# Four-block sandwich kernel: reordered delta-rule scan, wide ternary weight preparation, and rope weights prepared one stage earlier

## Chip, cores and metric

One NeuronCore of a Trainium2 chip runs the whole kernel. The metric is device time in microseconds (us) of one execution; the median of the runs is what counts. The engines are called PE (TensorE, matrix multiplies), DVE (VectorE), ACT (ScalarE), POOL (GpSimd) and SP (SyncE, which only issues DMAs here).

## What is computed

The input x has 8 sequences of 512 tokens with 512 features. Four blocks follow each other, each wrapped in two layer norms and a residual:

```python
x = x + layernorm(delta_attention(layernorm(x)))   # gated delta rule, 6 heads of 64
x = x + layernorm(ternary_ffn(layernorm(x)))       # ternary weights, relu squared, rms norm
x = x + layernorm(rope_attention(layernorm(x)))    # causal, 16 heads of 32
x = x + layernorm(fp4_ffn(layernorm(x)))           # fp4 weights, SwiGLU
```

In the first block q, k and v are projections of 384 features each, followed by a causal convolution over 4 tokens and a silu; then, for each head, a recurrence runs over the tokens:

```python
S = S * exp(g_t)
u = b_t * (v_t - k_t @ S)
S = S + outer(k_t, u)
o_t = (q_t * scale) @ S
```

The output is normalised per head, gated with the silu of another projection and projected back to 512 features. In the second block each group of 64 weights is turned into -1, 0 or +1 times the group's mean magnitude, on the chip, before the block starts.

## The kernel before

`sandwich` runs the blocks one after the other: `delta_attention` (names da_), `ternary_ffn` (tf_, its weight preparation tq_), `rope_attention` (ra_, its preparation rq_) and `fp4_ffn` (fp_). Inside each block every engine has its own program, written out by hand, and semaphore counters hold them together: `wait(eng, ev["x"], i, k)` makes an engine wait until event x of sequence i has happened k times. Every engine works its list in order, so the place of a call in an engine's `trip` is its place in that engine's queue. There is no scheduler.

The delta stage has one trip for each of the 8 sequences (`each_pair`: trip 0 alone, trips 1 to 4 as a hardware loop of pairs, 5 to 7 unrolled). A sequence is worked as a scan over four chunks of 128 tokens. The trip of sequence i does four things at once: it inverts the small triangular systems of sequence i (spread_rows L655, small_inverses L1233 to L1242, then doubling levels L665 to L704 that fill the matrices X and XO); it projects and convolves the next sequence, `nxt` (project L568 to L570, nine column blocks; first_tap on ACT L892, convolve on DVE L1171); it finishes the previous sequence, `prv` (output norm L1142, gate, output projection, layer norm L275 and residual L281); and it runs the scan of sequence i, the loop over chunks c at the end of the trip.

In that loop PE does, for chunk c: state_products (L722: keys and queries times the state S, 6 products 128x128 each against a block-diagonal state), differences (L621 and L622: the cumulated decays of all token pairs for `nxt`, from the decay rows rg that POOL makes in L1042; ACT turns them into exponentials E), solve (L732 and L735: X times the right side), products (L632: key-key and query-key blocks of `nxt`), the new state (L743), the output (L748) and turn_values (L639, L642: transposes of v and k of `nxt`). Beside it DVE does right_side (L1269 and L1271: rhs), lower_blocks (L1209 into NL), decay_q (L1274, t2), decay_state (L1279), new_state (L1287), output (L1293), attention_blocks (L1209 into AT), vn (L1225) and kd (L1229). The output products wait for t2, which L1293 adds to them afterwards. After the last chunk PE waits for vn and kd, then turns the normalised input of the sequence after `nxt` (transposes L219, sixteen of them), and the next trip's spread_rows begins.

At the head of a trip DVE runs small_inverses, then cut_lo (L231, the low halves of the turned input, xT_lo, which the first projection waits for), the norms' sums, and scale_output (L1142). Before the loop over chunks DVE runs the last convolutions and coefficients, then post_apply (L275 and L281 of `prv`) and front (L169 and on: the layer norm's statistics two sequences ahead), key_decay, and only then right_side of chunk 0. ACT makes the decays eg, er and et (L916 to L918) after its last activation (L897). POOL does place L1054, roots L1066, gated L1071, late_blocks L1062, key_norms L1075 and decay_rows L1042.

The ternary preparation handles 32 tiles of 128x512 with two buffers: ACT makes magnitudes and signs (L1479, L1480), PE sums the groups (L1489), DVE makes scale, keep and mag (L1496, L1499, L1504), and POOL multiplies mag by the sign into the weights (L1469). ACT waits for POOL of two tiles earlier. The rope preparation stands as a block of its own between the second and third stage: SP loads the weights and constants, DVE scales them (L1806, L1807), ACT rounds them to the high half, and DVE makes the low halves (L1810, L1811). DVE first waits for all constants.

## Time and profile before

| what | us |
|---|---|
| median of 3 runs | 3931.2 (3930.75 to 3951.88) |
| the profiled execution | 3944.44 |
| its span, first to last instruction | 3942.4 |
| delta stage, begin and 8 trips | 31 to 1457 |
| ternary preparation | 1457 to 1541 |
| ternary stage | 1541 to 2073 |
| rope preparation | 2073 to 2107 |
| rope stage | 2107 to 3195 |
| fp4 stage | 3195 to 3942 |

The profile is that of one execution; its own time is 13.2 us above the median of the runs. A timeline row gives start, duration, engine, line, operation, output and inputs, the shape and the number of instructions merged, and in square brackets how long the engine stood idle ahead of it and what released it. A windows row gives the busy time of each engine in a stretch, with the granted clock of TensorE as a share of full speed. Instructions of one engine overlap a little at their ends, and a matmul's duration includes its pipeline.

### The profile page before, as it was taken

What the parts mean: (1) busy time and instruction counts of PE and PEld (TensorE: products, weight loads), DVE (VectorE), ACT (ScalarE), POOL (GpSimd) and SP (SyncE); (2) the same over time, 40 slices, a digit from 0 to 9 for tenths busy, and PEclk for the clock granted to TensorE, in tenths of its full rate; (3) what the DMA queues carried; (4) which work ended last, traced back from release to release, by engine and by line L of the source; (5) the groups of instructions that cost most, each with busy time, mean ns of one, the idle gap of its engine ahead of it and who ended that gap; (6) DMA issues with size and microseconds to landing.
All of it is one profiled execution on the core that took longest, in us unless ns stands there. A gap on an engine that the chain in (4) does not pass through costs nothing. (4 is left out here: it accounts for less than half of the span.)

```text
span 3942.4 us, 71784 instructions
## 1 busy us (share of the span) xinstructions
PE 3214.7 (82%) x28992; PEld 1884.8 (48%) x28992; DVE 2150.2 (55%) x4235; ACT 1105.9 (28%) x2096; POOL 960.5 (24%) x772
## 2 busy tenths in 40 slices
PE   4889788897988744999984877877787769999998
PEld 2676666666776731444432333333343324444443
DVE  5444645546554336888885566566656565333232
ACT  3123121232322114333332332233233322111121
POOL 0011211112111114777771111111111123111111
PEclk9889898998999655999997888988898879999999
DMA  2000000000000023000001000000000032000000
GB/s 86 7 12 2 33 31 6 33 2 33 23 2 22 13 73 119 1 0 0 0 1 62 1 1 1 1 1 1 1 1 1 1 76 57 11 21 11 11 11 22
DMA packets 40859, 78.10 MB, mean 20 GB/s; under 512 B 4104, under 2 KB 8968, under 8 KB 40584
## 3 DMA queue, kind: packets, MB, share of 16 engines
q1 hardware_dynamic: 40584, 74.06, 5.8%
q8 instruction: 218, 3.57, 0.4%
q14 instruction: 57, 0.47, 0.0%
HBM read 57.27 MB, written 16.78 MB: 19 GB/s over the span
## 5 line engine op out<-in xcount | busy, mean ns | idle before, releaser
L2159 DVE TENSOR_REDUCE ra_mx<-ra_s 128x1 f32<-128x128 f32 (+3 forms) x512 | 227.4, 485 | 108.2 <-PE ra_s L1928 102.6
L2542 DVE SCALAR_TENSOR_TENSOR fp_h<-fp_up,fp_silu 128x512 f32<-128x512 f32 x88 | 60.9, 692 | 396.1 <-issue 196.6
L1171 DVE SCALAR_TENSOR_TENSOR da_acc<-da_b,da_taps,da_acc 128x511 f32<-128x511 f32 (+2 forms) x216 | 161.6, 748 | 146.6 <-ACT da_acc L892 141.5
L2066 ACT ACTIVATE ra_prob<-ra_t 128x512 f32<-128x512 f32 (+3 forms) x512 | 196.7, 439 | 157.3 <-PE ra_t L1953 153.3
L2498 POOL TENSOR_TENSOR fp_h_lo<-fp_h,fp_h_hi 128x512 f16<-128x512 f32 x88 | 108.0, 1228 | 516.7 <-ACT fp_h_hi L2474 516.7
L1535 PE MATMUL tf_y<-tf_w,tf_h_hi 128*128 128x512 bf16 x512 | 194.7, 380 | 25.1 <-DVE tf_h_lo L1656 25.1
L1925 PE MATMUL ra_s<-ra_kT,ra_qT 64*128 64x128 f16 (+3 forms) x512 | 94.0, 363 | 136.2 <-DVE ra_mx L2159 126.3
L1611 POOL TENSOR_TENSOR tf_sq<-tf_h 128x512 f32<-128x512 f32 x120 | 177.8, 1482 | 80.7 <-DVE tf_h L1651 79.6
L1556 PE MATMUL tf_z<-tf_xT_hi,tf_w 128*128 128x512 f16 x512 | 195.2, 381 | 1.4 <-DVE tf_xT_lo L231 1.4
L1557 PE MATMUL tf_z<-tf_xT_lo,tf_w 128*128 128x512 f16 x512 | 195.1, 381 | 0.0
L1536 PE MATMUL tf_y<-tf_w,tf_h_lo 128*128 128x512 bf16 x512 | 194.0, 379 | 0.0
L1651 DVE TENSOR_TENSOR tf_h<-tf_relu 128x512 f32<-128x512 f32 x128 | 138.1, 1079 | 57.6 <-ACT tf_relu L1584 52.2
L1966 PE MATMUL ra_at<-ra_prob,ra_val 128*32 128x512 f32 (+3 forms) x1024 | 168.0, 475 | 0.0
L1969 PE MATMUL ra_den<-ra_prob,ra_tally 128*32 128x512 f32 (+3 forms) x1024 | 167.9, 475 | 0.0
L1616 POOL TENSOR_TENSOR tf_total<-tf_total,tf_sq 128x512 f32<-128x512 f32 x120 | 164.7, 1373 | 9.4
L1884 PE MATMUL ra_t<-ra_w_hi,ra_xT_hi 128*128 128x512 f16 x384 | 146.7, 382 | 15.9 <-issue 14.5
L1584 ACT ACTIVATE tf_relu<-tf_z 128x512 f32<-128x512 f32 x128 | 76.4, 597 | 290.8 <-PE tf_z L1557 276.9
L2423 PE MATMUL fp_gate<-fp_xT_hi,fp_w_hi 128*128 128x512 f16 x352 | 135.3, 384 | 19.4 <-ACT fp_silu L2470 15.0
L2097 POOL TENSOR_TENSOR ra_prob<-ra_prob,ra_table 128x256 f32<-128x256 f32 x64 | 60.8, 950 | 366.4 <-DVE ra_prob L2134 366.4
L1885 PE MATMUL ra_t<-ra_w_lo,ra_xT_hi 128*128 128x512 f16 x384 | 146.5, 382 | 0.0
L1886 PE MATMUL ra_t<-ra_w_hi,ra_xT_lo 128*128 128x512 f16 x384 | 146.5, 382 | 0.0
L692 PE MATMUL da_b<-da_X,da_PB 64*64 64x32 f32 x2304 | 145.5, 226 | 0.1
(373 smaller groups left out, 8320.4 us busy)
## 6 DMA issues: line engine op xcount, KB each, us to landing
fp_words<-fp_words SPq DMA_DIRECT2D x33, 256.0 KB
da_x_in<-x SPq DMA_DIRECT2D x8, 1024.0 KB, 5.3
da_x_res<-x SPq DMA_DIRECT2D x8, 1024.0 KB, 5.2
mixed<-da_x_res SPq DMA_DIRECT2D x8, 1024.0 KB, 4.3
io_x<-mixed SPq DMA_DIRECT2D x8, 1024.0 KB, 13.2
out<-io_x SPq DMA_DIRECT2D x8, 1024.0 KB, 4.3
fp_scl<-fp_scales SPq DMA_DIRECT2D x33, 128.0 KB
tq_stage<-W_fc_T SPq DMA_DIRECT2D x16, 256.0 KB, 6.9
```

Source lines behind the costliest of these rows:

```text
L1171: dve.scalar_tensor_tensor(out=ac, in0=B[bank][:, 0:T - back], scalar=taps[:, n, TAPS - 1 - back:TAPS - back], in1=ac, op0=ALU.mult, op1=A ...
L1535: pe.matmul(y_ps[t][:, :], hh[:, n % 2, tok], w2[:, n, :], start=(n == 0), stop=False)
L1536: mm = pe.matmul(y_ps[t][:, :], hl[:, n % 2, tok], w2[:, n, :], start=False, stop=(n == HC0 - 1))
L1556: pe.matmul(z_ps[n % 2][:, :], w1[:, k, hid], ln.hi[:, k, :], start=(k == 0), stop=False)
L1557: mm = pe.matmul(z_ps[n % 2][:, :], w1[:, k, hid], ln.lo[:, k, :], start=False, stop=(k == KC - 1))
L1611: pool.tensor_tensor(total[:, :] if n == 0 else sq[:, :], h[:, n % 2, :], h[:, n % 2, :], ALU.mult).then_inc(ev["sq_ready"].sem, 1)
L1616: pool.tensor_tensor(total[:, :], total[:, :], sq[:, :], ALU.add).then_inc(ev["total_ready"].sem, 1)
L1884: pe.matmul(out, lh(k), rh(k), start=(k == 0), stop=False)
L1966: pe.matmul(at_ps[a_ * HD:(a_ + 1) * HD, k * P:T], val[:, k, 2 * j + e, :], wedge(j, e, k), start=(k == 0), stop=(k == TT - 1))
L1969: mm = pe.matmul(den_ps[b * HD:(b + 1) * HD, k * P:T], tally[:, g, :], wedge(j, e, k), start=(g == 0 and k == 0), stop=(g == QUADS - 1 and ...
L2066: act.activation(wedge(j, e, k), t_ps[step(j, k, e) % RING][:, k * P:T], ACT.Exp, scale=SCORE_SCALE).then_inc(ev["exp_done"].sem, 1)
L2159: dve.reduce_max(mx[:, j % 2, t, e:e + 1], s_ps[e][:, 0:(t + 1) * P], AX).then_inc(ev["mx_ready"].sem, 1)
```

## The change

The delta stage is rewritten inside its trips; the mathematics stays. The state S is kept without its zero blocks (128x192 in place of 128x384), so that state_products becomes 12 products with 64 contraction rows and 64 columns each, one for each head and kind, alternately on the two halves of the partitions. differences sums 384 columns in one product with fixed weights in place of three of 128 each. products is cut into first_products (two head pairs) ahead of solve and last_products behind it; turn_values moves ahead of solve, and differences of chunk c+1 moves behind the outputs of chunk c. The output products no longer wait for t2, since right_side now makes both decayed terms ahead of solve. The norm's sixteen transposes are cut into four groups, the first of which waits for nothing, the others for vn, kd and AT. On DVE, cut_lo comes ahead of small_inverses, front moves from the end of the trip to behind the first convolution, post_apply is cut into post_normalise (behind the norms of the keys) and post_add (inside chunk 0), and attention_blocks comes behind vn and kd. late_blocks moves from POOL to ACT, decays(0) on ACT moves ahead of the last activation, and on POOL roots comes ahead of place and decay_rows(0) ahead of key_norms.

The ternary preparation now takes 16 tiles of 128x1024 with three buffers, and DVE does the last multiplication. The rope weights are loaded during the ternary stage, and ACT and DVE cut them into halves inside its first trip, after hidden blocks 5 to 12; the rope preparation as a stage of its own is gone, and its constants are loaded while the rope stage already runs.

PE's trip:

```diff
             def trip(i, par, first, last, ahead):
                 nxt, prv = at(i, 1), at(i, -1)
-                if not last:
-                    ln.transposes(pe, nxt)
+                for k, free in enumerate((None, "vn_ready", "kd_ready", "at_ready")):
+                    if free:
+                        wait(pe, ev[free], i)
+                    if not last:
+                        ln.transposes(pe, nxt, range(k, k + 1))
                 spread_rows(i)
...
+                    wait(pe, ev["conv"], nxt, 3 * 8)
+                    differences(nxt, 0)
                     cumulate(nxt)
                     wait(pe, ev["ex_ready"], nxt)
-                    wait(pe, ev["conv"], nxt)
-                    wait(pe, ev["qkv_ready"], nxt)
                 for c in range(TT):
                     state_products(i, c, par)
                     if not last:
-                        differences(nxt, c)
+                        if c == 0:
+                            wait(pe, ev["conv"], nxt)
+                        first_products(nxt, c, 1 - par)
+                        if c == 0:
+                            wait(pe, ev["qkv_ready"], nxt)
+                        turn_values(nxt, c, 1 - par)
                     solve(i, c)
                     if not last:
-                        products(nxt, c, 1 - par)
+                        last_products(nxt, c, 1 - par)
                     outputs(i, c)
-                    if not last:
-                        turn_values(nxt, c, 1 - par)
+                    if not last and c + 1 < TT:
+                        differences(nxt, c + 1)
```

PE's differences:

```diff
                 for p in range(2):
-                    for u in range(NG):
-                        pe.matmul(B[p][:, toks(u)], rg[:, 2 * u + p, :], tri, start=True, stop=False)
-                        mm = pe.matmul(B[p][:, toks(u)], ident16[:, :], future[:, :], start=False, stop=True)
+                    pe.matmul(B[p][:, 0:NG * P], ident16[:, :], future[:, :].unsqueeze(1).broadcast_to([P, NG, P]), start=True, stop=False)
+                    pe.matmul(B[p][:, 0:NG * P], strict, rg[:, p:GH:2, :], start=False, stop=True).then_inc(ev["diff_ready"].sem, 1)
```

ACT's trip:

```diff
                     activate(nxt, 7, other)
+                    decays(nxt, 0)
+                    decay_sums(nxt, other)
                     activate(nxt, 8, other)
-                    decay_sums(nxt, other)
```

POOL's trip:

```diff
             def trip(i, par, first, last, ahead):
                 if not last:
-                    key_norms(nxt)
                     wait(pool, ev["g_ready"], nxt)
                     decay_rows(nxt, 0)
+                    key_norms(nxt)
```

DVE's trip:

```diff
             def trip(i, par, first, last, ahead):
-                small_inverses(i)
-                if not last:
-                    ln.cut_lo(dve, nxt)
                 if not first:
                     square_sum(prv, TT - 1)
                     output_scales(prv, other)
-                clear_state(i)
-                if not last:
-                    convolve(nxt, 0, 0)
+                if not last:
+                    ln.cut_lo(dve, nxt)
+                small_inverses(i)
                 if not first:
                     scale_output(prv)
+                clear_state(i)
+                if not last:
+                    convolve(nxt, 0, 0)
+                if ahead:
+                    front(at(i, 2))
...
                     key_query_norms(nxt)
-                    convolve(nxt, 8, 1)
+                if not first:
+                    post_normalise(prv)
+                if not last:
+                    convolve(nxt, 8, 5)
                     coefficients(nxt, other, chain)
-                if not first:
-                    post_apply(prv)
-                if ahead:
-                    front(at(i, 2))
```

DVE in the ternary preparation:

```diff
                     dve.wait_ge(keep_ready, n + 1)
-                    if n >= 2:
-                        dve.wait_ge(tern_ready, n - 1)
                     dve.tensor_tensor(mag[:, b, :], keep[:, b, :], scale[:, b, :], ALU.mult).then_inc(mag_ready, 1)
+                    dve.wait_ge(mag_ready, n + 1)
+                    dve.wait_ge(sign_ready, n + 1)
+                    dve.tensor_tensor(dst(n), mag[:, b, :], w_sign[:, b, :], ALU.mult).then_inc(tern_ready, 1)
```

The new class of the rope weights, and its call by DVE in the ternary stage:

```diff
+    def cut_lo(self, dve, k):
+        dve.wait_ge(self.hi_ready, 2 * (k + 1))
+        dve.scalar_tensor_tensor(out=self.w_lo[:, k, :], in0=self.raw[:, k, 0:ROPE_COLS], scalar=self.scale[:, k:k + 1],
+                                 in1=self.w_hi[:, k, :], op0=ALU.mult, op1=ALU.subtract).then_inc(self.lo_ready, 1)
...
+                    if first and n in LO_AT:
+                        rope_w.cut_lo(dve, LO_AT.index(n))
```

PE's list before, in a trip of the delta stage, from chunk 0's output to chunk 1's solve (AT are the attention blocks, qk the turned queries and keys, E is waited for by its counter):

```order
L743 MATMUL da_recur<-da_t,da_kd 64x64 x5
L748 MATMUL da_qs<-da_t,da_AT 128x64 [waits da_t2_ready]
L748 MATMUL da_qs<-da_t,da_AT 128x64 x5
L639 MATMUL da_b<-const_ident,da_v 128x128 [waits da_e_ready]
...
L642 MATMUL da_b<-const_ident,da_qk 128x128 x3
...
L722 MATMUL da_recur<-da_S,da_qk 128x128 [waits da_o_ready,da_s_ready]
...
L722 MATMUL da_qs<-da_S,da_qk 128x128 x3
L621 MATMUL da_b<-da_mats,da_rg 128x128 [waits da_kd_ready,da_vn_ready,da_rg_ready]
L622 MATMUL da_b<-da_future,const_ident 128x128
...
L732 MATMUL da_recur<-da_rhs,da_X 64x64 [waits da_rhs_ready,da_xo_ready,da_xl_ready]
```

And the same stretch of PE's list now:

```order
L753 MATMUL da_recur<-da_decayed,da_kd 64x64 x5
L757 MATMUL da_qs<-da_decayed,da_AT 128x64 x6
L623 MATMUL da_b<-da_future,const_ident 128x384 [waits da_kd_ready,da_vn_ready,da_rg_ready]
L624 MATMUL da_b<-da_rg,da_mats 128x384
...
L731 MATMUL da_recur<-da_S,da_qk 128x64 [waits da_o_ready,da_s_ready]
L731 MATMUL da_qs<-da_S,da_qk 128x64
...
L631 MATMUL da_b<-da_qk 128x256 [waits da_at_ready,da_nl_ready]
...
L647 MATMUL da_b<-const_ident,da_v 128x128 [waits da_e_ready]
...
L650 MATMUL da_b<-const_ident,da_qk 128x128 x3
L742 MATMUL da_recur<-da_rhs,da_X 64x64 [waits da_rhs_ready,da_xo_ready,da_xl_ready]
```

The outputs' wait for t2 is gone; differences now stands directly behind the outputs and waits there for vn and kd, which DVE makes only after the outputs; the products and the transposes of v and k stand between state_products and solve, where differences stood.

DVE's list before, from the last convolution of a trip to chunk 0's right side (po is the output norm of the previous sequence, ln the input norm two sequences ahead):

```order
L1195 RECIPROCAL da_cj<-da_den 128x24 [waits da_dve_small]
...
L275 TENSOR_SCALAR da_ln_x<-da_ln_x,da_po_mv,da_po_rs 128x512 [waits da_po_rs,da_dve_small]
L275 TENSOR_SCALAR da_ln_x<-da_ln_x,da_po_mv,da_po_rs 128x512 x3
...
L281 TENSOR_TENSOR da_x_res<-da_x_res,da_ln_x 128x512 [waits da_po_y_read,da_res_loaded]
...
L169 BN_STATS da_ln_stats<-da_x_in 128x6 [waits da_x_loaded]
...
L1202 TENSOR_TENSOR da_kdc<-da_er,da_cj 128x24 [waits da_ex_ready,da_ln_chain]
L1269 TENSOR_TENSOR da_t<-da_recur,da_eg 128x384 [waits da_ks_ready,da_dve_small]
L1271 TENSOR_TENSOR da_rhs<-da_vn,da_t 128x384 [waits da_t1_ready]
```

And now:

```order
L1191 TENSOR_SCALAR da_norms<-da_qs 128x48 [waits da_ss_done]
L275 TENSOR_SCALAR da_ln_x<-da_ln_x,da_po_mv,da_po_rs 128x512 [waits da_po_rs]
L275 TENSOR_SCALAR da_ln_x<-da_ln_x,da_po_mv,da_po_rs 128x512 x3
...
L1186 SCALAR_TENSOR_TENSOR da_acc<-da_b,da_taps,da_acc 128x511 [waits da_tap0]
...
L1210 RECIPROCAL da_cj<-da_den 128x24 [waits da_dve_small]
...
L1291 TENSOR_TENSOR da_decayed<-da_recur,da_eg 128x6x64 [waits da_ks_ready,da_dve_small]
L1291 TENSOR_TENSOR da_decayed<-da_qs,da_eg 128x6x64
L1295 TENSOR_TENSOR da_rhs<-da_vn,da_decayed 128x384 [waits da_t1_ready]
```

The residual's addition and the statistics have left this place, and the normalisation stands ahead of the last convolution.

DVE's list before, at the head of a trip (X and step are the small inverses, xT_lo the low halves of the turned input):

```order
L1240 TENSOR_TENSOR da_step<-da_b,da_X 128x24 [waits da_x8_step]
L1242 TENSOR_TENSOR da_X<-da_X,da_step 128x24 [waits da_x8_step]
...
L231 TENSOR_TENSOR da_xT_lo<-da_b,da_xT_hi 128x512 [waits da_ln_hi]
...
L1131 TENSOR_REDUCE da_ms<-da_sq 128x6 [waits da_osq_ready]
...
L1137 TENSOR_SCALAR da_under<-da_under 128x24 [waits da_under_ready]
```

And now:

```order
L1143 TENSOR_REDUCE da_ms<-da_sq 128x6 [waits da_osq_ready]
...
L1149 TENSOR_SCALAR da_under<-da_under 128x24 [waits da_under_ready]
...
L231 TENSOR_TENSOR da_xT_lo<-da_recur,da_xT_hi 128x512 [waits da_ln_hi]
...
L231 TENSOR_TENSOR da_xT_lo<-da_b,da_xT_hi 128x512 [waits da_ln_hi]
...
L1254 SCALAR_TENSOR_TENSOR da_X<-da_b,da_cols 128x24x7 [waits da_nlb_ready]
...
L1261 TENSOR_TENSOR da_step<-da_b,da_X 128x144 [waits da_x8_step]
```

The low halves now come ahead of the small inverses.

## Rows read from the trace of the kernel before

**Rows 1.** Windows: busy time by engine, clock and DMA, for three stretches of the span.

```profile
150.00:1457.00 1307.00, 1083.78 (x15148) 872.90 (x15148) 646.01 (x1508) 311.35 (x564) 220.68 (x169) 0.86 0.05 18
1457.00:1541.00 84.00, 19.40 (x32) 3.30 (x32) 58.25 (x96) 36.69 (x64) 37.09 (x35) 0.50 0.58 200
2076.00:2108.00 32.00, 0.00 (x0) 0.00 (x0) 15.11 (x18) 7.68 (x8) 3.24 (x8) 0.50 0.49 180
```

**Rows 2.** Waits of PE, 150 to 1457: released by, total us, times, longest.

```profile
PE da_qs L748 <- DVE da_t L1274: 53.5, 28, 2.4
...
PE da_b L568 <- DVE da_xT_lo L231: 32.4, 7, 4.7
```

**Rows 3.** Timeline of DVE at the head of the trip that starts at 641.

```profile
644.86 2.48 DVE L231 TENSOR_TENSOR da_xT_lo<-da_b,da_xT_hi 128x512 f16<-128x512 f32 x4
...
654.45 3.57 DVE L1142 TENSOR_TENSOR da_o<-da_o,da_rn 128x384 f32<-128x384 f32 x4
```

**Rows 4.** Timeline of PE in that trip's loop over chunks.

```profile
735.54 1.64 PE L722 MATMUL da_recur<-da_S,da_qk 128*128 128x128 f32 x6 [4.58 <-ACT da_et L918]
...
744.15 0.88 PE L732 MATMUL da_recur<-da_rhs,da_X 64*64 64x64 f32 x12 [3.52 <-DVE da_rhs L1271]
...
773.54 1.61 PE L632 MATMUL da_b<-da_qk 64*128 64x128 f32 x24
...
777.42 1.55 PE L748 MATMUL da_qs<-da_t,da_AT 128*128 128x64 f32 x12 [1.78 <-DVE da_t L1274]
...
779.71 0.91 PE L722 MATMUL da_recur<-da_S,da_qk 128*128 128x128 f32 x6
...
782.19 0.46 PE L621 MATMUL da_b<-da_mats,da_rg 128*128 128x128 f32 x2 [0.91 <-DVE da_kd L1229]
...
784.30 0.91 PE L732 MATMUL da_recur<-da_rhs,da_X 64*64 64x64 f32 x12
...
796.13 3.65 PE L219 MATMUL da_b<-const_ident,da_ln_x 128*128 128x128 f32 x16 [2.15 <-DVE da_kd L1229]
799.71 4.51 PE L655 MATMUL da_b<-da_NL,da_pick 32*32 32x168 f32 x155
```

**Rows 5.** Timeline of DVE ahead of chunk 0 and in it, same trip.

```profile
733.76 3.17 DVE L275 TENSOR_SCALAR da_ln_x<-da_ln_x,da_po_mv,da_po_rs 128x512 f32<-128x512 f32 x4
...
739.25 2.46 DVE L169 BATCH_NORM_STATS2 da_ln_stats<-da_x_in 128x6 f32<-128x512 f32 x4
...
754.64 0.55 DVE L1225 TENSOR_TENSOR da_vn<-da_b,da_nk 128x384 f32<-128x384 f32 x1
```

**Rows 6.** Windows of chunk 2 of that trip and of its end.

```profile
771.90:784.30 12.40, 9.64 (x109) 8.66 (x108) 7.94 (x23) 1.47 (x3) 2.25 (x2) 1.00 0.00 0
784.30:796.10 11.80, 7.31 (x68) 6.61 (x67) 5.14 (x16) 0.98 (x2) 0.82 (x1) 0.74 0.01 2
```

**Rows 7.** Timeline in the ternary preparation: POOL's multiplication and DVE's.

```profile
1494.54 1.15 POOL L1469 TENSOR_TENSOR tf_w<-tq_mag,tq_w_sign 128x512 bf16<-128x512 bf16 x1 [1.08 <-DVE tq_mag L1504]
...
1496.35 0.43 DVE L1504 TENSOR_TENSOR tq_mag<-tq_keep,tq_scale 128x512 bf16<-128x512 bf16 x1
```

**Rows 8.** Timeline of DVE from the ternary stage's end to the rope stage's start.

```profile
2070.00 2.50 DVE L281 TENSOR_TENSOR io_x<-io_x,tf_po_tmp 128x512 f32<-128x512 f32 x4
2092.39 1.02 DVE L1806 TENSOR_SCALAR rq_wf<-rq_stage,rq_rms_w 128x1536 f32<-128x1536 f32 x1 [19.89 <-DMA ra_tally<-den_mats]
...
2097.45 1.75 DVE L1810 TENSOR_TENSOR ra_w_lo<-rq_wf,ra_w_hi 128x1536 f16<-128x1536 f32 x1
...
2107.12 2.47 DVE L169 BATCH_NORM_STATS2 ra_ln_stats<-io_x 128x6 f32<-128x512 f32 x4 [0.50 <-PEq L1752]
```

**Rows 9.** POOL's key norms, same trip; line L275 over all trips, ns min/median/max; table loads.

```profile
730.13 4.22 POOL L1075 TENSOR_TENSOR da_nk<-da_norms,da_root 128x24 f32<-128x24 f32 x1 [6.53 <-DVE da_norms L1176]
L275 DVE TENSOR_SCALAR da_ln_x<-da_ln_x,da_po_mv,da_po_rs x32: 533/544/1795, 396.4 to 1448.6; 128x512 f32<-128x512 f32 x32
733.55 1.28 ACT L916 ACT_TABLE_LOAD   x1
```

More of the change, by code:

```diff
@@ L628, in products, with last_products @@
                     wait(pe, ev["at_ready"], i, c)
-                for first, other in ((2, GC), (4, 0)):
-                    for u in range(NG):
-                        for p in range(2):
-                            mm = pe.matmul(B[first + p][:, toks(u)], qk[par][rows(p), GC + u, toks(c)], qk[par][rows(p), other + u, toks(c)],
-                                           start=True, stop=True)
-                mm.then_inc(ev["kk_ready"].sem, 1)
+                products(i, c, par, range(2))
+            def last_products(i, c, par):
+                products(i, c, par, range(2, NG))
             def turn_values(i, c, par):
@@ L941, in cut_corner_p, with late_blocks @@
                 act.activation(PB[LATE, g, :, :], eights(B[XY_AT[g]])[LATE], ACT.Copy).then_inc(ev["pi_ready"].sem, 1)
+            def late_blocks(i, g):
+                if g == 0:
+                    wait(act, ev["x_ready"], i)
+                act.activation(XO[LATE, group(g), :], X[LATE, group(g), :], ACT.Copy).then_inc(ev["xl_ready"].sem, 1)
             def cut_corner_x(i, g):
@@ L1005, in trip @@
                     cut_corner_p(i, g_)
+                for g_ in range(GROUPS):
+                    late_blocks(i, g_)
                 if not first:
@@ L1081, in trip @@
                 if not first:
-                    roots(prv)
                     gated(prv, 1 - par)
-                for g_ in range(GROUPS):
-                    late_blocks(i, g_)
-                wait(pool, ev["xl_ready"], i)
+                if ahead:
+                    ln.rstd(pool, at(i, 2))
                 if not first:
@@ L1523, in ternary_ffn, with _ @@
         block = running.enter_context(nc.Block())
+        @block.sync
+        def _(sp):
+            rope_w.load(sp)
         @block.tensor
```

398 lines of the change are left out of this document (214 added, 184 removed).

## Prediction, before the changed kernel ran

> **What bounds the kernel now.** I read the windows by stage first. In the delta stage PE is busy 1083.8 of 1307 us, DVE 646, ACT 311 and POOL 221, at a mean granted clock of 0.86 [rows 1]: PE is the engine to follow, and 223 us are its idle time. Both preparations are the contrary: PE does next to nothing there (19.4 of 84 us, and 0 of 32) [rows 1], so each is worth what its own slowest chain takes. The ternary, rope and fp4 stages themselves are touched at their edges only.
>
> The waits of PE in the delta stage come next. The two that the change names outright are the outputs' wait for t2 (53.5 us, 28 times) and the first projection's wait for xT_lo (32.4 us, 7 times) [rows 2]. The timeline of a steady trip shows the rest: ahead of chunk 0 PE stands 4.58 us for the decays et and 3.52 us for rhs [rows 4], while DVE normalises the previous output (3.17 us from 733.76) and, at 739.25, starts the statistics of the input two sequences ahead (2.46 us) [rows 5]. Chunk 2, from solve to solve, is a window of 12.4 us [rows 6]; the three intervals from chunk 0's solve (744.15) to chunk 3's take 40.2 us. From there to the next trip's first row work at 799.71 takes 15.4 us, 2.15 of it waiting for kd before the sixteen transposes [rows 4].
>
> **The change part by part: a delta trip.** I price a steady trip and multiply by 7 (there are 8 trips, and the last has no next sequence to prepare).
>
> Start of the trip. The four low halves take 2.48 us and stand behind small_inverses, until 647.3 [rows 3]; PE waits 32.4/7 = 4.6 us for them [rows 2]. Ahead of small_inverses they hide under spread_rows, which takes 4.5 us [rows 4]. What is late next is DVE: the norm's sums are still in front, scale_output (3.57 us) [rows 3] now stands ahead of the first convolution and the statistics (2.46 us) [rows 5] behind it, but PE has projections and levels to work from. I take -4.5, bounds -4.6 to 0.
>
> Ahead of chunk 0. The idle time is 4.58 + 3.52 = 8.1 us [rows 4]. The residual's addition and the statistics leave DVE's path, and the decays are made one activation earlier on ACT, so both waits shrink. What comes in their place on PE is the work moved ahead of solve: two thirds of the products, 2/3 x 1.61 = 1.1 us at full clock [rows 4], and the transposes of v and k, some 1.5 us (the two rows stand between 777.42 + 1.55 and 779.71 [rows 4], which bounds them at 0.7 at full clock; I double it for a low one). differences of chunk 0 also waits for the eighth convolution there. I take 8.1 - 1.1 - 1.5 - 1.0 = 4.5 saved, bounds 0 to 8.
>
> Three intervals between solves. From chunk 2's 12.4 us the t2 wait of 1.78 goes. state_products runs from 779.71 to 782.19 - 0.91, 1.6 us. Its new products use one half of the rows each; the products, which are of that form already, do 12 of 64 rows and 128 columns in 1.61 us [rows 4], so 12 of 64 columns are an estimated 0.8: -0.8. Against it, differences directly behind the outputs waits for output, vn and kd on DVE, 3 x 0.55 = 1.65 us [rows 5]; before, turn_values and state_products stood in between and covered most of it. The 0.91 us that differences waits for kd now [rows 4] are part of that and fall away. So 12.4 - 1.8 - 0.8 - 0.9 + 1.65 = 10.6, -1.8 an interval and -5.4 for three. Bounds: all waits only change place, 0; no new wait, -10.
>
> End of the trip. After chunk 3's solve PE now has one third of the products (0.5), the outputs, and the transposes, but neither turn_values nor the rest of the products. From rows: solve 773.54 - 771.90 = 1.6, products 0.5, ACT's copy of the solution 0.5 (1.47 for three instructions of a chunk [rows 6]), the new state 0.5 (from 773.54 + 1.61 to the wait ahead of 777.42), the outputs 1.55, the transposes 3.65, with perhaps 1.2 us of waiting for vn, kd and AT [rows 4]: 9.5 us in place of 15.4. That is -5.9, bounds -3 to -7.
>
> New costs. ACT gets late_blocks and, since the decays come between two silus, two more table loads of 1.28 us [rows 9] in a trip; ACT is busy 311 of 1307 us [rows 1], which hides them unless they stand ahead of et. They may stand there, as 1.28 does now. With the lower clock that a shorter trip may bring I put +2.3 for all of it, bounds 0 to +6. The Trainium skill, in "ScalarE: Activation LUTs", section "Table sets: the hidden batching unit", speaks against such an order: functions are best batched by table set. This trace agrees on the price of one load, 1.28 us [rows 9]; by that rule the two loads would cost a trip their whole 2.6 us, where ACT's idle time would hide them.
>
> Sum of a trip: -4.5 - 4.5 - 5.4 - 5.9 + 2.3 = -18.0; times 7 = -126. Adding the bounds, -4.6 - 8 - 10 - 7 + 0 = -29.6 a trip (-207) at best, and 0 + 0 + 0 - 3 + 6 = +3 (+21) at worst; all bounds on one side together are unlikely.
>
> **The preparations.** Ternary: a tile of 512 takes about 2.3 us now, as POOL's 1.15 us stands in the ring with two buffers and waits 1.08 us for DVE each time [rows 7]. DVE is busy 58.25/32 = 1.82 us a tile [rows 1]. The new multiplication on DVE has the shape of mag, 0.43 us [rows 7], so 2.25 us at most, at the old tile width; half as many instructions save the fixed part of each, which no row splits off. Of the stretch's 84 us, 32 x 2.3 = 73.6 are the ring. DVE alone then needs 58.25 + 32 x 0.43 = 72.0 at most; if mag-like instructions of double width cost 1.7 times as much, 61. POOL's last 1.15 us and the barrier behind it go too. I take -8, bounds 0 to -12.
>
> Rope: the last residual ends at 2072.5, the next layer norm starts at 2107.12 [rows 8], 34.6 us, of which DVE waits 19.89 for a constant and works 14 on weights [rows 8]. Without the stage some 1.2 us of border remain: -33. The work moves into the ternary stage's first trip: DVE's low halves took from 2097.45 to 2107.12 - 0.50, 9.2 us [rows 8], ACT's high halves 7.68 [rows 1]. They now stand among the squares and low halves that PE waits for in that stage, one of four pieces at a time; the trace of before shows no such neighbour. I take half of DVE's part as exposed, +5, bounds 0 to +9.2. The constants must now land behind the layer norm of the rope stage, whose first product uses them some 14 us in; hidden. Together -28, bounds -23 to -33.
>
> **The sum.** -126 - 8 - 28 = -162 us, against the profiled execution 3944.4 - 162 = 3782. That execution lies 13.2 us above the median of the runs, 3931.2; I forecast the median, 3931.2 - 162 = 3769.
>
> **The rivals.** (B) The waits change place. In the loop and ahead of chunk 0 the chain from solve through outputs, vn, kd and differences to the next solve is as long as the old one; only the start (-4.5) and the end (-5.9) gain. For it: kd already is what PE waits for at the end (2.15 us) [rows 4]. Against it: the t2 wait really has no need. 7 x 10.4 = 73, and 36 of the preparations: 3931 - 109 = 3822.
>
> (C) The delta stage gains nothing: what DVE sheds ahead of chunk 0 returns as later convolutions at the head of the next trip, since front and scale_output now precede them. Only the preparations remain: 3931 - 36 = 3895.
>
> (D) The other side: the clock. While PE was at work 7.31 of 11.8 us the granted clock was 0.74; with 9.64 of 12.4 it was 1.00 [rows 6]. state_products took 1.64 us a half in the first case's neighbourhood and 0.91 in the second [rows 4], 1.8 times as long. If the new loop, with its wait directly behind the outputs, runs at 1.2 GHz throughout, PE's 9.64 - 0.8 = 8.8 us become 15.9, with 1.8 of waits 17.7 an interval in place of 13.4 (40.2/3): +4.3 x 4 = +17. The start still gives -4.5, the end, at 1.8 times its PE work, -2.5, and ahead of chunk 0 nothing: +10 a trip, +70 - 36 = +34: 3965. It is slower than before from 7 x (4(p - 13.4) - 7) = 36, an interval p of 16.4 us. Against it: the loop is to be fuller of PE work than now, 8.8 of 10.6.
>
> (E) DVE and POOL block each other. post_normalise now falls beside the key norms, 4.22 us on POOL [rows 9]. One of line L275's instructions took 1795 ns where the median is 544, yet 733.76, the first of four, starts while the key norms (730.13 + 4.22) still run [rows 5, 9], and no long stall is seen. If the last convolution is held until the key norms end, some 3.5 us, six trips lose 21: 3790. The Trainium skill, "SBUF — State Buffer", section "SBUF: two separate sides", describes the two engines' shared port pair as a lock held for a whole instruction. By that rule the stall comes every trip; the trace so far shows one slow instruction of four at most, so it agrees only in part.
>
> **How the numbers follow.** The forecast (3769, with its own sizes between 3725 and 3805) has 0.60, (E) 0.07, (B) 0.21, (C) 0.08, (D) 0.04. The range goes from 3715, where the loop gains most of its bound, to 3855, beyond (B) and halfway to (C); some 0.1 lies above it and 0.06 below. A difference of 1% is 39 us, about what a measurement of this kernel can tell from no change. The forecast, (E) and (B) are faster by more, 0.88; of (C), at -36, a third is too, 0.02, so faster is 0.90; the rest of (C) and most of (D) are within 1%, 0.07; slower by more has 0.03.
>
> **What would show it.** Right: PE's wait for xT_lo is gone from its list of waits; the output products wait for no t2; the interval of solves is 10 to 12 us; from chunk 3's solve to spread_rows it is 9 to 10 us; the layer norm of the rope stage starts within 2 us of the ternary residual; the ternary preparation is 5 to 10 us shorter. Wrong: differences waits over 2 us for kd in each chunk, or solve(0) still for rhs (B); PE waits for convolutions at the head of the trip (C); a granted clock under 0.7 throughout the loop (D); L275 rows of several us beside the key norms (E).

## The result

The changed kernel takes 3752.95 us (median of 4 runs, 3744.84 to 3772.84) where the kernel before takes 3933.96 (4 runs, 3930.75 to 3951.88). The ratio is 0.9538, with a 95% interval from 0.949 to 0.9587: faster by 4.6%. The forecast was 3769, 16 us above what was measured.

The profiled execution took 3757.32 us, its span is 3755.3. Where the 187 us between the two spans lie, by stage, from the starts of the marker instructions in both timelines (the last residual addition of a stage, the first layer norm of the next):

| stretch | before | after | difference | forecast |
|---|---|---|---|---|
| start to the delta stage's last addition | 1450.9 | 1318.6 | -132.3 | -126 |
| to the ternary stage's first layer norm | 91.0 | 77.0 | -14.0 | -8 |
| ternary stage to its last addition | 529.9 | 539.5 | +9.6 | +5 |
| to the rope stage's first layer norm | 35.3 | 1.7 | -33.6 | -33 |
| rope stage | 1084.7 | 1064.3 | -20.4 | 0 |
| fp4 stage | 750.6 | 754.2 | +3.6 | 0 |

The waits of PE in the delta stage, after, which answer to [rows 2]:

```profile
PE da_b L623 <- DVE da_kd L1250: 36.8, 21, 2.0
PE da_recur L742 <- DVE da_rhs L1295: 22.4, 26, 5.5
PE da_b L602 <- POOL da_o L1086: 12.3, 1, 12.3
PE da_recur L731 <- ACT da_et L931: 7.6, 7, 1.2
```

The waits for t2 and for xT_lo are gone from the list, the wait for et is down from 4.5 us a trip to 1.1, and in their place stands a wait that was small before: the differences (L623) wait for kd, 21 times, 1.75 us each. The timeline of PE shows it in chunk 1 of the trip that starts at 863:

```profile
978.67 0.88 PE L742 MATMUL da_recur<-da_rhs,da_X 64*64 64x64 f32 x12 [0.20 <-DVE da_rhs L1295]
...
981.47 1.55 PE L757 MATMUL da_qs<-da_decayed,da_AT 128*128 128x64 f32 x12
...
984.70 0.32 PE L623 MATMUL da_b<-da_future,const_ident 128*128 128x384 bf16 x1 [1.67 <-DVE da_kd L1250]
```

The outputs (L757) follow at once, where [rows 4] has 1.78 us ahead of them; the 1.67 us now come behind them. I cut all seven trips that have a next sequence at the same five places of PE's timeline (the first spread_rows, the first projection, cumulate, the four solves, the next spread_rows). The means in us:

| stretch of a trip | before | after | difference | forecast |
|---|---|---|---|---|
| spread_rows to projection | 10.6 | 5.1 | -5.5 | -4.5 |
| projection to cumulate | 83.2 | 86.1 | +2.9 | (new costs) +2.3 |
| cumulate to first solve | 13.1 | 6.4 | -6.7 | -4.5 |
| three intervals between solves | 41.6 | 40.1 | -1.5 | -5.4 |
| last solve to spread_rows | 14.4 | 7.9 | -6.5 | -5.9 |
| trip | 162.9 | 145.5 | -17.4 | -18.0 |

The differences of chunk 0, 1.6 us, moved from behind cumulate to ahead of it, so that the second and third rows are -5.1 and +1.3 for the same work. Seven trips give 121.5 of the 132.3 us; the stretch ahead of them gave 5.7, the last trip 5.1. The windows of one loop, after (the granted clock is the third number from the end):

```profile
955.34:963.45 8.11, 5.64 (x52) 4.31 (x53) 7.87 (x17) 5.28 (x10) 5.82 (x2) 1.00 0.01 2
963.45:978.67 15.22, 13.14 (x96) 9.72 (x97) 9.93 (x28) 2.73 (x4) 2.67 (x2) 0.66 0.13 48
978.67:991.50 12.83, 10.96 (x96) 8.01 (x97) 9.08 (x27) 1.47 (x3) 2.42 (x2) 0.87 0.31 108
991.50:1002.71 11.21, 9.34 (x97) 7.19 (x97) 7.25 (x23) 1.36 (x3) 0.82 (x1) 1.00 0.01 2
```

The third interval, at a granted clock of 1.00 (2.4 GHz), takes 11.2 us against 12.4 in [rows 6] at the same clock; the first, at 0.66 (partly at 1.2 GHz), takes 15.2. So the third interval is 1.2 us shorter at full clock, and this is not seen in the mean. Over the seven trips the first interval is shorter by 1.6 us and the second by 0.2, and the third is longer by 0.3: the third has the full clock in four of seven trips before and in two after. Where the second and the third ran at a lower clock, they are no shorter: 12.6 to 13.4 us before and 12.8 to 12.9 after at 0.87, some 14.2 both before and after at 0.76.

The second interval has the full clock in two trips and takes 12.7 us there all the same, where the second profile of before (experiment 10) has 12.4 and 12.6 at that clock. PE waits for rhs, which DVE makes behind the normalisation (L196); its four instructions, 1.91 us long in the trip above, take 3.06 beside POOL's decay rows (835.43 to 837.22):

```profile
827.55:840.20 12.65, 9.33 (x96) 7.19 (x97) 10.15 (x27) 1.36 (x3) 2.61 (x2) 1.00 0.37 115
834.89 3.06 DVE L196 TENSOR_SCALAR da_ln_x<-da_x_in,da_ln_mv,da_ln_rs 128x512 f32<-128x512 f32 x4
840.20 0.88 PE L742 MATMUL da_recur<-da_rhs,da_X 64*64 64x64 f32 x12 [1.64 <-DVE da_rhs L1295]
```

The 8 us ahead of chunk 0 had 1.00 in the windows above. Before, in the trip that starts at 800, that stretch had a low clock, with PE busy 6.3 of 14 us, and so had the first interval behind it:

```profile
893.15:907.10 13.95, 6.29 (x39) 5.83 (x39) 12.87 (x28) 4.16 (x9) 6.60 (x3) 0.72 0.20 76
907.10:923.74 16.64, 13.59 (x108) 12.68 (x109) 9.77 (x27) 1.47 (x3) 2.25 (x2) 0.72 0.23 69
```

The rope stage's start and the ternary stage's first trip, where the weights are now cut:

```profile
1933.30 2.49 DVE L281 TENSOR_TENSOR io_x<-io_x,tf_po_tmp 128x512 f32<-128x512 f32 x4
1936.80 2.47 DVE L169 BATCH_NORM_STATS2 ra_ln_stats<-io_x 128x6 f32<-128x512 f32 x4 [1.02 <-PEq L134]
```

```profile
1433.46 2.60 DVE L1463 SCALAR_TENSOR_TENSOR rw_w_lo<-tf_rope_raw,tf_rope_scale,rw_w_hi 128x1536 f16<-128x1536 f32 x1
1435.97 1.77 DVE L1465 SCALAR_TENSOR_TENSOR rw_wo_lo<-tf_rope_raw,rw_wo_hi 128x512 f16<-128x512 f32 x1
```

```profile
1434.52 2.68 POOL L1691 TENSOR_TENSOR tf_total<-tf_total,tf_sq 128x512 f32<-128x512 f32 x1
```

The first of these fences is DVE at the border, the second DVE in the first ternary trip, the third POOL in the same moment. The border is 1.0 us of idle time where 34.6 us stood [rows 8]. But a low half of 1536 columns takes 2.60 us on DVE where 1.75 is in [rows 8], with POOL at rest there (the old instruction only subtracts, the new one multiplies as well; experiment 8 has the new one with and without a product of POOL's beside it); and POOL's sum beside it takes 2.68, where the same line takes 1.27 to 1.28 us in the blocks just ahead. The sum ends 1.1 us behind the low half (1437.20 and 1436.06), and the next low half 0.5 us behind the sum (1437.74): each engine's instruction holds the other's up until it ends.

### The profile page after: what moved, and what is told of

The parts are those of the page before. It is cut to its first block and busy times, and to the rows that moved or that the text cites. A ratio compares the mean times of both kernels' runs of the same rounds, so it can differ in the third digit from the quotient of the medians.

```text
span 3755.3 us, 70754 instructions
## 1 busy us (share of the span) xinstructions
PE 3175.1 (85%) x28608; PEld 1800.4 (48%) x28608; DVE 2142.1 (57%) x4148; ACT 1131.8 (30%) x2102; POOL 924.2 (25%) x716
## 5 line engine op out<-in xcount | busy, mean ns | idle before, releaser
L1608 PE MATMUL tf_y<-tf_w,tf_h_hi 128*128 128x512 bf16 x512 | 195.1, 381 | 32.0 <-DVE tf_h_lo L1731 31.9
L700 PE MATMUL da_b<-da_X,da_PB 64*64 64x32 f32 x2304 | 154.0, 232 | 0.2
L702 PE MATMUL da_b<-da_PB,da_X 64*64 64x32 f32 x2304 | 153.8, 231 | 0.0
L1915 PE MATMUL ra_t<-rw_w_hi,ra_xT_hi 128*128 128x512 f16 x384 | 145.6, 379 | 1.4 <-DVE ra_xT_lo L231 1.4
L1916 PE MATMUL ra_t<-rw_w_lo,ra_xT_hi 128*128 128x512 f16 x384 | 145.5, 379 | 0.0
```

The source lines that it names most:

```text
L1608: pe.matmul(y_ps[t][:, :], hh[:, n % 2, tok], w2[:, n, :], start=(n == 0), stop=False)
```

## The experiments

Each kernel ran on one chip with the kernel before; ratios are against that. The first nine rest on the changed kernel, and their stage times come from their own profiles.

**1. The preparations alone.** The delta stage of before is put back whole, all else stays changed (the diff of the section on the change, read the other way, in this one function):

```diff
 def delta_attention(nc, consts, a, load_x, store_x, seqs=SEQS):
...
-        ln = LayerNormFront(s, None, ident, half, banks=[re_ps, B[0], B[1], B[2]], x_at=lambda i, t: x_in[:, t, :])
+        ln = LayerNormFront(s, None, ident, half, banks=B[0:4], x_at=lambda i, t: x_in[:, t, :])
...
```

> The changed kernel with the delta stage of before; ternary preparation and rope weights stay as changed. If the preparations give what the two profiles show by themselves (-14 in the ternary preparation, +9.6 in the ternary stage, -33.6 at the border, +1.2 ahead of the first rope tile: -37), the time is some 37 us below before, 3897. If the 20 us that the rope stage lost between the two profiles belong to the rope weights' new place, it is some 57 below, 3877, with rope trips of 129.7 us in its profile. If they belong to neither (the clock falling differently), the rope trips vary between 129 and 138 again, or by chance not, and nothing in the text of the kernel decides it.

Measured: 3904.48 against 3945.55, ratio 0.9895 (0.9864 to 0.9925), -41 us. The ternary preparation takes 77.9 us, the ternary stage 539.1, the border 1.7: the three sizes of the table above. The rope stage takes 1077.2 us, with trips from 129.9 to 132.4. So the preparations are worth some 40 us, and of the rope stage's 20 us at most a part goes with them.

**2. The low halves late again.**

```diff
-                if not last:
-                    ln.cut_lo(dve, nxt)
                 small_inverses(i)
+                if not last:
+                    ln.cut_lo(dve, nxt)
```

> The changed kernel with small_inverses ahead of the low halves again. Theory: the first projection waits some 4 us for xT_lo again, spread to projection grows from 5.0 to some 9.5 us, of which the rest of the trip gives little back: +4 a trip, +29 us in all. Rival: what the start gains is lost by the first product to wait for a convolution, so that the head of the trip is bound by VectorE anyway: +0 to +8 us in all.

Measured: 3790.25, ratio 0.9589 (0.9556 to 0.9622). As an interval this is not separated from the changed kernel's 0.9538; at its point the ratio is 20 us above, as the profile says by stretch: spread_rows to projection 9.9 us in place of 5.1, and the wait is back:

```profile
PE da_b L571 <- DVE da_xT_lo L231: 32.3, 7, 4.7
```

That is the 32.4 of [rows 2] to a tenth. The stretch behind it takes 84.2 us, against 86.1 in the changed kernel and 84.7 in its second profile (below): at most 2 us of the start's gain are lost again there.

**3. The addition and the statistics ahead of chunk 0 again.**

```diff
                     coefficients(nxt, other, chain)
+                if not first:
+                    post_add(prv)
+                if ahead:
+                    front(at(i, 2))
                 for c in range(TT):
```

(Their calls elsewhere go, and POOL's part of the statistics moves behind the key norms.)

> The changed kernel with the residual's addition and the statistics ahead of chunk 0 again. Theory: rhs of chunk 0 comes later by what VectorE does there, 2.5 + 3.2 us less the slack of now (TensorE waits 1.4 us for it now): +5 us in each of 6 trips between the cumulated decays and the first solve, less 2 us in chunk 0, which loses the addition: +18 to +30 us. Rival: the decays' table load sets the start of chunk 0, and moving work off VectorE there was worth nothing: within 6 us.

Measured: 3788.79, ratio 0.9601 (0.9568 to 0.9633), an interval that still overlaps the changed kernel's; at its point 25 us above. The profile shows the place: cumulate to first solve takes 11.2 us in place of 6.4, and the wait for rhs is

```profile
PE da_recur L742 <- DVE da_rhs L1295: 52.2, 29, 7.9
```

52.2 against 22.4: +29.8 us. The theory's size holds at the point and in the waits; the rival falls, DVE's place there was the cost.

**4. The differences behind the state products.**

```diff
                     state_products(i, c, par)
                     if not last:
                         if c == 0:
                             wait(pe, ev["conv"], nxt)
+                        else:
+                            differences(nxt, c)
...
-                    if not last and c + 1 < TT:
-                        differences(nxt, c + 1)
```

> The changed kernel with the differences of chunk c+1 behind its state products instead of ahead of them. Theory: the 1.7 us for which the differences wait for kd are the cost of their new place, and the state products, which need only the output and the new state, cover most of it: -0.5 to -1 us an interval between solves, 21 intervals, -10 to -20 us. Rival: the exponentials then come later, the transposes of v and k wait for them instead, and the interval stays or grows: 0 to +15 us.

Measured: 3734.57, ratio 0.9456 (0.9421 to 0.9491): about 30 us below the changed kernel, more than expected (the two intervals just touch). Three intervals take 37.3 us in place of 40.1. The list of waits has no kd; the state products wait for the output instead (17.7 us, 24 times) and the solves longer for rhs (32.9):

```profile
PE da_recur L742 <- DVE da_rhs L1295: 32.9, 22, 5.5
PE da_recur L731 <- DVE da_o L1307: 17.7, 24, 0.7
```

So the place directly behind the outputs costs something, and no place is free.

**5 and 6. vn and kd earlier; the residual spread.**

```diff
                         if c == 0:
                             wait(dve, ev["p_done"], i)
+                            key_decay(nxt, chain)
+                        wait(dve, ev["rhs_ready"], i, c + 1)
+                        scaled_values(nxt, c)
                         lower_blocks(nxt, c)
                     if c + 1 < TT:
                         new_state(i, c)
+                    if not last:
+                        scaled_keys(nxt, c)
                     output(i, c)
                     if not last:
-                        if c == 0:
-                            key_decay(nxt, chain)
-                        scaled_values(nxt, c)
-                        scaled_keys(nxt, c)
                         attention_blocks(nxt, c)
```

The second has besides (post_add takes a half of the four steps):

```diff
-                    if not first and c == 0:
-                        post_add(prv)
-                    if ahead and c == 1:
+                    if not first and c < 2:
+                        post_add(prv, c)
+                    if ahead and c == 2:
                         normalise(at(i, 2))
```

> The changed kernel with vn ahead of the lower blocks and kd ahead of the output on VectorE, differences still directly behind the outputs. Theory: the 1.7 us in which TensorE waits for kd in 3 of 4 chunks go, since vn and kd are then made while TensorE solves and while the output products run: -1.5 us an interval at the same clock, 21 intervals, -20 to -30 us, and the wait for vn at the end of a trip (0.7) goes as well. Rival: in chunk 0 and 1 the residual's addition and the normalisation then bind, TensorE waits for rhs instead, and only chunk 2 gains: -5 to -12 us.

> As the run before, with the residual's addition cut in halves over chunks 0 and 1 and the normalisation moved to chunk 2. If the wait for rhs binds in the run before, this one takes it away and is 8 to 15 us below it; if not, the two are within 5 us.

Measured: 3727.52, ratio 0.9454 (0.9417 to 0.9491), and 3701.58, ratio 0.9388 (0.9357 to 0.9419). kd is gone from both lists of waits. In the first the wait for rhs grows from 22.4 to 42.6 us over the stage, as the rival said, and the second brings it to 35.4; three intervals take 38.5 and 34.6 us. The first has the theory's size, 33 us by the ratios (its interval just touches the changed kernel's). The second takes 26 us more, above the 8 to 15 expected and well above the 7 by which that wait fell; the mean granted clock of the three intervals is 0.80 in the first and 0.87 in the second. So kd was what PE waited for, and the addition and the normalisation bound next, as the rival said, while most of the second's gain goes with the higher clock and not with a shorter wait.

**7. The last ternary product on POOL again,** at the new width:

```diff
+                for n in range(TILES):
+                    pool.wait_ge(mag_ready, n + 1)
+                    pool.wait_ge(sign_ready, n + 1)
+                    pool.tensor_tensor(dst(n), mag[:, n % RING, :], w_sign[:, n % RING, :], ALU.mult).then_inc(tern_ready, 1)
```

> The changed kernel with the last product of the ternary preparation on GpSimd again, still 1024 wide with three buffers. If VectorE's 3.7 us a tile are what bounds the changed preparation, the tile falls to some 3.1 us and the stretch from 77 to 68 or so: -8 us. If GpSimd's 2.2 us for the product, or what the two engines take from each other, binds, the stretch stays at 77 or grows, and it was the move to VectorE that made the gain.

Measured: 3768.93, ratio 0.9562 (0.9514 to 0.9609); the preparation takes 83.8 us in place of 77.0, a tile 4.0 in place of 3.7. The first theory falls. The timelines of the two engines show why:

```profile
1376.60 2.11 POOL L1528 TENSOR_TENSOR tf_w<-tq_mag,tq_w_sign 128x1024 bf16<-128x1024 bf16 x1 [1.89 <-DVE tq_mag L1574]
```

```profile
1377.57 2.22 DVE L1569 SCALAR_TENSOR_TENSOR tq_keep<-tq_scale,tq_w_abs 128x1024 bf16<-128x1024 bf16 x1
1379.83 0.69 DVE L1574 TENSOR_TENSOR tq_mag<-tq_keep,tq_scale 128x1024 bf16<-128x1024 bf16 x1
```

keep takes 2.22 us where it takes 1.22 in the changed kernel, and ends 1.1 us after POOL's product (1378.71). On DVE the product takes 0.69:

```profile
1358.19 0.69 DVE L1571 TENSOR_TENSOR tf_w<-tq_mag,tq_w_sign 128x1024 bf16<-128x1024 bf16 x1
```

So the move to DVE is half of the 14 us (6.8). The other half goes with the width, the third buffer and the scales that DVE now makes one tile ahead; no run parts these.

**8. The low halves in pieces of 512 columns.**

```diff
-        HI_AT, LO_AT = (5, 7, 9, 11), (6, 8, 10, 12)
+        HI_AT, LO_AT = (2, 5, 8, 11), (3, 3, 4, 4, 6, 6, 7, 7, 9, 10, 11, 12, 13, 14, 15, 15)
```

> The changed kernel with the low halves of the rope weights cut in 16 pieces of 512 columns, spread over hidden blocks 3 to 15 of the first ternary trip, and the high halves after blocks 2, 5, 8 and 11. If the 9.6 us that the ternary stage lost come from 2.4 us of VectorE in one piece, which TensorE's two buffers cannot bridge, pieces of 0.7 us hide in VectorE's slack and the stage is back at 531 to 534 us: -6 to -8 us. If VectorE has no slack in the first trip, the loss stays at 8 to 10 us.

Measured: 3758.0, ratio 0.9528 (0.9484 to 0.9573), the ternary stage 544.6 us, 5 more. The expectation falls: beside POOL's products a piece takes 1.52 to 1.76 us, not 0.7. The one piece without such a product beside it, only POOL's `pow` over 4 columns (L209), takes 0.74:

```profile
1434.13 1.53 DVE L1467 SCALAR_TENSOR_TENSOR rw_w_lo<-tf_rope_raw,tf_rope_scale,rw_w_hi 128x512 f16<-128x512 f32 x1
1455.75 0.74 DVE L1467 SCALAR_TENSOR_TENSOR rw_w_lo<-tf_rope_raw,tf_rope_scale,rw_w_hi 128x512 f16<-128x512 f32 x1
```

The sixteen pieces take 24.8 us of DVE where the eight instructions took 17.4: each but that one is held until POOL's own ends, however short it is. That this made the stage 5 us longer is argued and not shown, as the high halves were moved too.

**9. The differences cut in two.** On the kernel of experiment 6, with the low halves of the output weights in one instruction:

```diff
+                        else:
+                            differences(nxt, c, (1,))
...
                     if not last and c + 1 < TT:
-                        differences(nxt, c + 1)
+                        differences(nxt, c + 1, (0,))
```

> The run with early vn and kd and the spread residual, with two edits more in two stages, which the profile keeps apart. Delta stage: of the differences of chunk c+1 the first half stands behind the outputs, the second behind the state products. Theory: the first half covers the wait for the output and the second VectorE's right side, so that the wait for rhs (24 us over all trips) mostly goes and no other takes its place: -0.8 us an interval, -10 to -20 us. Rival: the exponentials of the second half come later and the transposes wait for them: within 5 us. Ternary stage: the low halves of the output weights are one instruction of 2048 columns at the last cut, and so five instructions in place of eight. If each instruction beside GpSimd's pays about 1 us on top of its own time, the stage falls from 539.5 to some 536; if only the columns count, it stays.

Measured: 3685.88 (5 runs, 3670.5 to 3691.77), ratio 0.9346 (0.9323 to 0.9369): the best of all, some 75 us below the changed kernel by the ratios. Three intervals take 31.9 us. One loop's windows:

```profile
915.95:925.92 9.97, 9.53 (x98) 7.17 (x97) 8.42 (x24) 2.64 (x4) 2.30 (x2) 1.00 0.00 1
925.92:935.86 9.94, 9.43 (x97) 7.14 (x97) 8.37 (x25) 1.47 (x3) 2.30 (x2) 1.00 0.14 52
935.86:946.41 10.55, 9.42 (x96) 7.12 (x97) 8.94 (x26) 1.47 (x3) 0.83 (x1) 1.00 0.48 153
```

PE is busy 9.5 of 10 us, and the clock stays at 1.00, in this trip and in the others (intervals of 9.4 to 10.6 us), two of seven first intervals excepted (15.6 and 15.7 us, at 0.57 and 0.56). The wait for rhs still is 29.5 us of 35.4 over the stage (the 24 us of the expectation leave out the last trip). So the theory that it mostly goes fell; the gain, some 16 us by the ratios, is more than that wait's fall of 6, and the rest goes with the clock: 0.94 in the mean of the three intervals, against 0.87 in experiment 6. The ternary stage takes 540.6 us: five instructions in place of eight (four of 2.60 us, one of 3.35) gain nothing there, so that this half of the expectation fell.

**10 and 11. Both kernels a second time.**

> The kernel before, profiled a second time. If the rope stage's 20 us between the two profiles are chance, its trips here lie near 130 us, or are spread differently from 129.8, 137.7, 131.7, 134.6, 131.9, 132.4; if they are a property of the kernel, the same trips are long again.

> The changed kernel, profiled a second time. If clock and trips repeat, its delta trips are 131.6, 140.6, 156.0, 150.4, 147.0, 147.4, 145.7 us again within 2 us and its rope trips 129.7; if the granted clock falls differently in each execution, single trips differ by 5 us and more while their sum stays within some 15 us.

Measured: 3939.11 and 3751.23. The kernel before has a rope stage of 1072.0 us this time, with trips of 130.1, 129.7, 129.1, 136.1, 134.1 and 126.3; the changed one 1061.3, with trips from 127.6 to 129.8. Delta trips of the changed kernel differ by up to 9 us from the first profile (156.0 and 146.9 for the third), their sum by 6.7 (1012.0 against 1018.7).

## Why the prediction held, and where it did not

The start. Right in mechanism and size: -5.5 us forecast as -4.5, and experiment 2 brings the wait back to a tenth.

Ahead of chunk 0. Right: -5.1 for the same work, forecast -4.5, and experiment 3 gives back 4.8. The moved work on PE was the price that I named; what was late next was et, 1.1 us a trip, and still rhs, 1.3 to 1.4 us in three of the seven.

The three intervals. Wrong in size: -1.5 for -5.4. The waits were priced right: the t2 wait went, kd's wait of 1.65 us came as 1.67. Two steps failed. The first is the price of state_products, -0.8 an interval: in the third interval, at full clock, they run from 999.23 to 1000.62.

```profile
999.23 0.32 PE L731 MATMUL da_recur<-da_S,da_qk 64*128 64x64 f32 x1
...
1000.62 1.09 PE L631 MATMUL da_b<-da_qk 64*128 64x256 f32 x8
```

That is 1.4 us where I had 0.8, and 1.6 before. I took twelve products of 64 columns to cost half of twelve of 128; the latter run from 773.54 to 775.08 in the kernel before, 1.5 us, so that half the columns saved a tenth. This is the 0.6 us between 11.2 and 10.6; what the other parts took more and less cancels (differences 0.4 less; products and outputs 0.3 more, with 0.2 of waiting for rhs). The second is the step that multiplied chunk 2's interval by three. The second interval, with the normalisation on DVE, took 12.7 us even at full clock, as PE waited 1.6 us for rhs; and at lower clocks the second and the third are no shorter than before. What the wait took and what the clock took is not parted by these runs. This is (B)'s mechanism in part, as the t2 wait was replaced by one almost as long, and (D)'s in a small part. Experiments 4 to 6 and 9 show that much of it was a matter of order: with vn and kd earlier, the residual spread and the differences cut in two, the three intervals take 31.9 us.

The end. Right: -6.5 for -5.9.

New costs, +2.3, were +1.3 in the stretch from the projection to cumulate, and in a second profile of the changed kernel they were near nothing (84.7 - 1.6 = 83.1 against 83.2 before). Of the table loads the timeline of ACT shows the two that matter, the exponentials' ahead of the decays and the silu's behind them:

```profile
956.33 1.28 ACT L938 ACT_TABLE_LOAD   x1
...
958.52 0.22 ACT L931 ACTIVATE da_et<-da_qs 128x12 f32<-128x12 f32 x1
958.75 1.28 ACT L910 ACT_TABLE_LOAD   x1
```

The second is behind et, where PE waits for nothing of it; the first stands ahead of et, as one did before [rows 9], and PE waits 1.1 us there. The Trainium skill's rule of batching by table set ("ScalarE: Activation LUTs", "Table sets: the hidden batching unit") could win at most that wait, 7.6 us over the stage; no run here tried it.

What the sum left out: the stage's begin (-5.7, with the same differences and transposes in the first sequence) and the last trip (-5.1; it alone differs by 6 us between the two profiles of the kernel before).

Of the signs I had named, the mean interval of 13.4 us lies outside the 10 to 12; the end of a trip, 7.9 us, and the ternary preparation, -14.0, lie beyond theirs on the better side.

The preparations. The border was right (-33.6 for -33). The ternary preparation was under-sized, -14.0 for -8 and outside my bounds of 0 to -12: a tile of 1024 takes 3.72 us, two of 512 took 4.6. Sixteen tiles are 59.5 us, close to the 61 that I had for DVE alone; the step that failed was to book only 8 of the 12.6 us between that and the ring's 73.6. The cut of the rope weights was also outside its bounds, +9.6 for +5 (0 to +9.2): I took DVE's durations from a stretch in which POOL rests, and they are 2.60 and 1.77 us beside POOL, not 1.75 and 0.69.

(E) did not come. The line over all trips (ns min/median/max), then the timelines of DVE and of POOL in one trip: L275 runs beside the key norms and never takes more than 548 ns. The one slow L275 of before, 1795 ns, on which (E) leaned, is the second of the four at 396.43 in the last two lines, which are of the kernel before: the key norms had ended, and POOL's decay rows (L1042) stood beside it.

```profile
L275 DVE TENSOR_SCALAR da_ln_x<-da_ln_x,da_po_mv,da_po_rs x32: 536/543/548, 356.7 to 1316.4; 128x512 f32<-128x512 f32 x32
```

```profile
955.31 1.90 DVE L275 TENSOR_SCALAR da_ln_x<-da_ln_x,da_po_mv,da_po_rs 128x512 f32<-128x512 f32 x4
...
959.90 1.43 DVE L1211 TENSOR_SCALAR da_ncj<-da_cj 128x24 f32<-128x24 f32 x1
```

```profile
955.47 4.39 POOL L1090 TENSOR_TENSOR da_nk<-da_norms,da_root 128x24 f32<-128x24 f32 x1 [0.87 <-DVE da_norms L1191]
959.83 1.46 POOL L1063 TENSOR_TENSOR da_rg<-da_mats,da_g 128x768 f32<-128x768 f32 x1
```

```profile
396.43 3.17 DVE L275 TENSOR_SCALAR da_ln_x<-da_ln_x,da_po_mv,da_po_rs 128x512 f32<-128x512 f32 x4
396.93 1.47 POOL L1042 TENSOR_TENSOR da_rg<-da_mats,da_g 128x768 f32<-128x768 f32 x1
```

The rule of the Trainium skill that I weighed ("SBUF — State Buffer", "SBUF: two separate sides", a lock for a whole instruction) does not agree with the key norms here, and there the measurement decides. It agrees elsewhere: keep, beside POOL's product, ends only after POOL's instruction (experiment 7), and L1211 with its 24 columns, which starts beside the decay rows (959.83 to 961.29), takes 1.43 us, against 0.18 in two of its eight executions, and ends right behind them.

The rope stage's -20.4 us were not in the forecast. Nothing in its steady trips was changed. A second profile of the kernel before has 12.7 us less there, so chance has a part; but all profiles of kernels with the new delta stage lie between 1061 and 1065 and those with the old one at 1072, 1077 and 1085. Why is open. Part of the forecast's closeness is thus luck: seven loops gave some 27 us less than the sum had, and the begin, the last trip and the rope stage, which it left out, gave 31 us.

## What to carry over

An interval priced at full clock is the price of the best case, and one chunk is not the others: before multiplying, look at each interval's granted clock and at what the partner engine does in it. Do not halve a product's time because its columns are halved; find a row of that size, or keep the old price as a bound. When a wait is taken away, ask which of the engine's instructions then stands behind the slower partner: here kd took the place of t2, and moving the differences or kd's producer gained time that the change had left. Durations of VectorE from a stretch in which GpSimd rests do not hold in one where it works; there, sixteen pieces cost more of VectorE's time than eight instructions.

## What the runs showed of the hardware

The order of the work changed the granted clock, not only the waits: in the trip shown of experiment 9 the loop kept 1.00 through three chunks, PE busy 9.5 of 10 us; in that of the changed kernel it fell to 0.66 in the first interval, after 8 us at 1.00 in which PE was busy 5.6, and was back at 1.00 by the third. Single trips of one kernel differ by up to 9 us between two executions.

At full clock twelve fp32 products with 64 contraction rows take 1.5 us with 128 columns each and 1.4 us with 64.

GpSimd's `pow` over 24 columns, 4.39 us long, held up none of VectorE's L275 beside it; its products over 512 to 1024 columns hold up VectorE's instruction until they end (2.22 us for 1.22, 1.43 for 0.18), and a product is held up by VectorE's (2.68 us for 1.27).
